# Head-mixing attention: the per-tile loop in another order, a VectorE operand in PSUM, half of a product on GpSimd

## Chip, core and metric

One core of one Trainium2 chip. The metric is the device time of one execution in microseconds (us), median over runs. The whole kernel is four attention layers and four feed-forward layers over one residual stream of 2048 tokens by 256 values; only the loop of the first attention layer changes.

## What is computed

The first layer mixes heads within a token. Each token's 256 values are 16 heads of 16; every head of the query attends to the 16 heads of the context at the same token:

```python
x = x + _L0_xattn_ref(_layernorm(x, axis=-1), ctx_1024, ctx_1024, ...)

def _L0_xattn_ref(Q, K, V, Wq, bq, Wk, bk, Wv, bv, Wo, bo):
    Qr = Q.reshape(B, L, H, HEAD_DIM)        # H = HEAD_DIM = 16
    ...
    Q_ = Qr @ Wq + bq                        # 16 -> 64
    K_ = Kr @ Wk + bk
    V_ = Vr @ Wv + bv
    scores = jnp.einsum('blhk,blgk->blhg', Q_, K_) / jnp.sqrt(jnp.float32(D_K))
    attn = jax.nn.softmax(scores, axis=-1)
    x = jnp.einsum('blhg,blgv->blhv', attn, V_)
    x = x.reshape(B, L, H * D_V)
    return x @ Wo + bo
```

So a token has 16 x 16 scores, each a sum over 16 products once the weights are folded into the query.

## The kernel before

`build` calls `setup`, then eight sublayers one after the other, with a barrier of all engines between them. `head_mix_attention` is the first. Its first block folds the weights: the projected query of a token becomes `QX`, 16 heads of 17 values (`W17`; the 17th is a bias of that head's scores), the context stays as it is (`CT`), and GpSimd makes a copy of it with head and dimension exchanged (`CI`, line 397). The output weights are folded to `WF`, and the bias is added to `X` ahead of the loop.

The second block is the loop over 16 tiles (`NT`) of 128 tokens, one token per partition. The steps of tile t, each on one engine:

- `dve_products1` (line 469, VectorE): `prod1`, the 16 x 16 x 16 = 4096 products of query and context, both operands in SBUF.
- `pe_scores` (line 525, TensorE): 32 transposing matmuls against the identity, 16 for each of two 128-column halves, which sum over the 16 dimensions in PSUM (`pS`). ScalarE copies the sum to SBUF (`ST`, line 569), and `pe_back` (line 533) turns it back with two transposes (`pB`).
- `dve_softmax` (VectorE): adds the bias of `QX` (480), takes the maximum (484), subtracts it (485); ScalarE takes the exponential (`ex`, 574); VectorE sums it (487), inverts the sum (488), scales (489) and makes `prod2` (492), 4096 products of weight and context, both operands in SBUF.
- `pe_mix` (TensorE): 32 transposing matmuls sum over g (`pU`, 541); ScalarE copies the sum (`UT`, 579); two matmuls against `WF` (547) give `pY`; `dve_add` (499) adds that to `X`.

Each buffer has two halves, and semaphores hold the order. Nothing plans it: every engine takes its instructions in the order in which the functions `_` at the end write them. VectorE takes products1(t+1), softmax(t), add(t-1) for a tile; TensorE scores(t+1), back(t+1), mix(t) with its projection; ScalarE exp(t), copy of scores t+1, copy of mix t. The middle of the loop is a hardware loop (`Fori`) over pairs of tiles, with the first and last tiles written out. GpSimd has nothing to do here.

The matmul's first argument is the output, the second the stationary operand, the third the moving one; rows of the profile show output, moving, stationary. A matmul of f32 that isn't a transpose shows as two instructions.

## Time and profile before

| | us |
|---|---|
| median of 3 runs | 2202.05 (2200.43 to 2205.87) |
| the profiled execution's own time | 2202.38 |
| its span, first to last instruction | 2200.7 |
| the changed loop in it, first product to last add | 70.2 to 278.5 |

The profile is one execution: each row names an engine, a line of the kernel, output and inputs, a count and a duration. In the timeline a row is a stretch of equal instructions with its start, and in brackets the idle time ahead of it and what ended it. The difference of two start times on one engine, the pitch, can be shorter than the duration, since an engine takes an independent instruction before the one ahead has quite ended. The layers after the loop start behind a barrier and don't touch its buffers.

### The profile page before, as it was taken

The numbers are of one execution on the slowest core, as the hardware profiler recorded it, in microseconds if no ns is written. First come the engines' busy times: TensorE is split into PE (matmuls) and PEld (weight loads), VectorE is DVE, ScalarE is ACT, GpSimd is POOL, SyncE is SP. The second block draws the span as 40 slices with busy tenths as digits, with TensorE's granted clock in tenths as the row PEclk, the third lists the DMA queues.
The fourth block names the chain that finished last, engine by engine and source line by source line (L and its number), as shares of the span: only waits on it lengthen the run. The fifth ranks groups of instructions, "written<-read, shape, count | busy, mean of one in ns | idle before, by whom it ended". The sixth has DMA issues, their size and how long they took to land. (4 is left out here: it accounts for less than half of the span.)

```text
span 2200.7 us, 24034 instructions
## 1 busy us (share of the span) xinstructions
PE 1642.5 (75%) x7935; PEld 1001.0 (45%) x7940; DVE 1130.2 (51%) x1995; ACT 681.2 (31%) x1162; POOL 329.8 (15%) x386
## 2 busy tenths in 40 slices
PE   4778726977889439999763799974999673059997
PEld 3677613763223225666541222234555453036665
DVE  3899766458998351111552788845122365730111
ACT  2000024032777272222232266643222221012221
POOL 2000021023000015311420100000000340013332
PEclk7989867987989759999986699997999895569999
DMA  4000010000000431111225522001000215004441
GB/s 137 0 0 0 0 41 0 13 10 1 1 1 1 165 119 45 45 44 39 72 97 195 110 59 59 1 23 31 0 0 0 81 39 143 30 20 115 114 115 19
DMA packets 109042, 109.34 MB, mean 50 GB/s; under 512 B 35393, under 2 KB 90497, under 8 KB 108705
## 3 DMA queue, kind: packets, MB, share of 16 engines
q1 hardware_dynamic: 99184, 90.37, 13.8%
q0 software_dynamic: 9776, 17.93, 3.8%
q8 instruction: 46, 0.75, 0.1%
q14 instruction: 36, 0.29, 0.0%
HBM read 79.67 MB, written 28.31 MB: 49 GB/s over the span
## 5 line engine op out<-in xcount | busy, mean ns | idle before, releaser
L827 ACT ACTIVATE m_PT<-m_pst 128x1024 f32<-128x1024 f32 x128 | 127.8, 1023 | 121.7 <-PE m_pst L768 121.7
L852 DVE TENSOR_REDUCE m_m<-m_ring 128x1 f32<-128x512 f32 x256 | 157.2, 680 | 15.2 <-PE m_ring L721 13.0
L1123 DVE TENSOR_REDUCE r_mx<-r_ring 128x2 f32<-128x1024 f32 x128 | 151.6, 1217 | 11.4 <-PE r_ring L1001 8.9
L1099 ACT ACTIVATE r_PT<-r_pst 128x512 f32<-128x512 f32 x256 | 136.1, 607 | 66.2 <-PE r_pst L1047 66.1
L721 PE MATMUL m_ring<-m_KA,m_QA 97*128 97x512 bf16 x256 | 95.4, 422 | 53.7 <-DMA m_QA<-m_ones 43.9
L3104 DVE TENSOR_TENSOR ee_y<-ee_py,e_b 128x256 f32<-128x256 f32 x32 | 13.6, 424 | 218.0 <-PE ee_py L3046 218.0
L2243 DVE TENSOR_TENSOR ce_av<-ce_gl,ce_pu 128x512 f32<-128x512 f32 x40 | 27.5, 687 | 181.8 <-ACT ce_gl L2211 181.8
L3036 PE MATMUL ee_ps<-ee_xgT,e_W 128*128 128x512 f32 x256 | 113.3, 601 | 0.9 <-ACT ee_xgT L3074 0.9
L3046 PE MATMUL ee_py<-e_W,ee_hid 128*128 128x256 f32 x512 | 112.6, 381 | 1.2 <-ACT ee_hid L3082 0.8
L3046 PEld LDWEIGHTS ee_py<-e_W,ee_hid 128*128 128x128 f32 x512 | 96.6, 190 | 16.4 <-issue 1.8
L541 PE MATMUL h_pU<-ident,h_prod 128*128 128x128 f32 x512 | 75.8, 320 | 30.2 <-DVE h_prod L492 30.2
L3082 ACT ACTIVATE ee_hid<-ee_ps,e_b 128x512 f32<-128x512 f32 x64 | 44.0, 687 | 167.4 <-PE ee_ps L3036 167.4
L541 PEld LDWEIGHTS h_pU<-ident,h_prod 128*128 128x128 f32 x512 | 72.0, 169 | 34.1 <-DVE h_prod L492 34.1
L2613 POOL COPY s_qT<-XNT 128x256 f32 x16 | 6.3, 396 | 519.0 <-DMA s_beta<-in_L_xattn_beta_dram 519.0
L721 PEld LDWEIGHTS m_ring<-m_KA,m_QA 97*128 97x128 bf16 x256 | 24.0, 100 | 125.2 <-DVE m_m L852 48.6
L768 PE MATMUL m_pst<-m_QA,m_KA 99*128 99x512 bf16 x256 | 78.9, 390 | 0.0
L2157 PE MATMUL ce_pg<-c_Wg,ce_xsT 128*128 x160 | 77.2, 606 | 0.4 <-issue 0.4
L3036 PEld LDWEIGHTS ee_ps<-ee_xgT,e_W 128*128 128x128 f32 x256 | 49.4, 193 | 60.2 <-issue 58.7
L2172 PE MATMUL ce_py<-c_Wd,ce_aT 128*128 x320 | 75.7, 379 | 0.8 <-ACT ce_aT L2215 0.8
L2157 PE MATMUL ce_pu<-c_Wu,ce_xsT 128*128 x160 | 75.3, 593 | 0.0
L1060 PE MATMUL r_pv<-r_PT,r_V 128*17 128x512 f32 x512 | 75.1, 661 | 0.2 <-ACT r_PT L1099 0.2
L3011 POOL DMA_INDIRECT out_dram<-ee_y,e_token x32 | 50.4, 1573 | 152.2 <-DVE ee_y L3106 150.0
(668 smaller groups left out, 3276.9 us busy)
## 6 DMA issues: line engine op xcount, KB each, us to landing
e_W<-in_L_ffn_W_dram SPq DMA_DIRECT2D x16, 1024.0 KB, 10.0
m_q_rows<-m_pieces SPq DMA_DIRECT2D x24, 256.0 KB
m_k_rows<-m_pieces SPq DMA_DIRECT2D x24, 256.0 KB
m_QA<-m_q_rows SPq DMA_DIRECT2D x16, 384.0 KB
m_KA<-m_k_rows SPq DMA_DIRECT2D x16, 384.0 KB
c_results_by_slot<-ce_ys SPq DMA_DIRECT2D x40, 128.0 KB, 1.7
c_Wg<-in_L_ffn_Wg_dram SPq DMA_DIRECT2D x1, 4096.0 KB, 15.0
c_Wu<-in_L_ffn_Wu_dram SPq DMA_DIRECT2D x1, 4096.0 KB, 25.1
```

What stands on the lines that cost most here:

```text
L541: ins = pe.matmul(pU[:, r, c * P:(c + 1) * P], prod2[:, r, g, c * P:(c + 1) * P], k.ident[:], start=g == 0, stop=g == H - 1, is_transpose= ...
L721: pe.matmul(bank(at), QA[0:SR, b % 2, h, qt * P:(qt + 1) * P], KA[0:SR, b % 2, h, :], start=True, stop=True).then_inc(ring_full, 1)
L768: ins = pe.matmul(pst[:, n % 2, kc * S:(kc + 1) * S], KA[0:R, b % 2, h, (2 * p + kc) * P:(2 * p + kc + 1) * P], QA[0:R, b % 2, h, :], star ...
L827: act.activation(PT[:, p, j, :, :].rearrange("p a s -> p (a s)"), pst[:, n % 2, :], ACT.Exp, scale=0.25).then_inc(exp_done, 1)
L852: v.tensor_reduce(m[:, Q % 2, n % 4, n // 4:n // 4 + 1], bank(at), AX.X, ALU.max).then_inc(ring_free, 1)
L1060: ins = pe.matmul(pv[j * 32:j * 32 + W17, :], V[:, Q // 4 * GT + kc, Q % 4 * HQ + j, :], PT[:, kc, j, :], start=kc == 0, stop=kc == GT - 1)
L1099: act.activation(PT[:, kc, j, :], pst[:, n % 3, :], ACT.Exp, scale=0.25).then_inc(exp_done, 1)
L1123: v.tensor_reduce(mx[:, Q % 2, qt, 2 * pair:2 * pair + 2], ring[:, at % 2, :, :], AX.X, ALU.max).then_inc(place_free, 1)
L2157: ins = pe.matmul(bank[:, j, :], xsT[:, j, c * P:(c + 1) * P], W[:, bass.ds(e, 1), c, :].squeeze(1), start=c == 0, stop=c == NC - 1)
L2172: ins = pe.matmul(py[:, 0:D], aT[:, j, f * P:(f + 1) * P], Wd[:, bass.ds(e, 1), f, :].squeeze(1), start=f == 0, stop=f == NF - 1)
L3036: ins = pe.matmul(ps[:, f % 4, :], W1[:, j, c, f * P:(f + 1) * P], xgT[:, j, c, :], start=c == 0, stop=c == NC - 1)
L3046: ins = pe.matmul(py[:, sb % 2, 0:D], hid[:, f, sb * P:(sb + 1) * P], W2[:, j, f, :], start=f == 0, stop=f == NF - 1)
```

## The change

Only the second block of `head_mix_attention` is rewritten.

- The first product is split by dimension: VectorE makes dimensions 0 to 7 (`VH = 8`), GpSimd dimensions 8 to 15, in an instruction of its own for each tile. VectorE reads the query for it from PSUM, where ScalarE copies it ahead (`up`, `act_query_up`); GpSimd reads it from SBUF.
- `ex` moves from SBUF to PSUM; scaling and the second product read it there. The buffers `pS`, `pB`, `pU`, `pY` take a bank for both halves in place of one for each, and each writer waits for the other half's reader.
- The bias isn't added by VectorE any more: for each of the two halves TensorE adds it with a matmul of the identity (stationary) and the bias, repeated over g (moving), on top of the transpose. Maximum and subtraction read `pB`.
- VectorE's order becomes centre(t) (maximum, subtraction), products1(t+1), mix(t), add(t-1). TensorE's becomes mix(t-1), scores(t+1), project(t-1), back(t+1). ScalarE's becomes exp(t), copy of mix t-1, copy of scores t+1, query copy t+2.
- All 16 tiles are written out; there is no hardware loop.

```diff
--- before.py
+++ after.py
@@ -444,158 +444,192 @@
...
+        VH = 8
         with ExitStack() as inner:
...
-            ex = k.sbuf("h_ex", [P, 2, H, H], FP32, inner)
...
-            pS = k.psum("h_pS", [P, 2, GN], FP32, inner)
-            pB = k.psum("h_pB", [P, 2, GN], FP32, inner)
-            pU = k.psum("h_pU", [P, 2, GN], FP32, inner)
-            pY = k.psum("h_pY", [P, 2, GN], FP32, inner)
+            up = k.psum("h_up", [P, 2, GN], FP32, inner)
+            pS = k.psum("h_pS", [P, 2, NC * P], FP32, inner)
+            pB = k.psum("h_pB", [P, 2, H, H], FP32, inner)
+            ex = k.psum("h_ex", [P, 2, H, H], FP32, inner)
+            pU = k.psum("h_pU", [P, 2, NC * P], FP32, inner)
+            pY = k.psum("h_pY", [P, 2, D], FP32, inner)
...
-            def dve_products1(v, t, r):
-
-                v.wait_ge(sumT, t + 1)
-                v.wait_ge(by_dim, NT)
-                v.tensor_tensor(prod1[:, r, :, :].rearrange("p i (h g) -> p i h g", h=H),
...
+            def over_heads(x, i0, i1):
+                return x[:, i0:i1, :].unsqueeze(2).broadcast_to([P, i1 - i0, H, H])
+            def by_heads(x, i0, i1):
+                return x[:, :, i0:i1].rearrange("p h i -> p i h").unsqueeze(3).broadcast_to([P, i1 - i0, H, H])
+            def dve_products1(v, t):
+                r = t % 2
+                if t == 0:
+                    v.wait_ge(by_dim, NT)
+                v.wait_ge(query_up, t + 1)
+                if t >= 2:
+                    v.wait_ge(sumT, t - 1)
+                v.tensor_tensor(prod1[:, r, 0:VH, :].rearrange("p i (h g) -> p i h g", h=H),
+                                by_heads(up[:, r, 0:H * W17].rearrange("p (h w) -> p h w", w=W17), 0, VH),
+                                over_heads(CI[:, t, :, :], 0, VH), ALU.mult).then_inc(prod1_ready, 1)
...
+            def dve_centre(v, t):
+                r = t % 2
                 v.wait_ge(back, t + 1)
+                v.tensor_reduce(rows[:, r, 0, :], pB[:, r, :, :], AX.X, ALU.max).then_inc(step, 1)
+                v.wait_ge(step, t * 4 + 1)
+                v.tensor_tensor(sc[:, r, :, :], pB[:, r, :, :], rows[:, r, 0, :].unsqueeze(2).broadcast_to([P, H, H]),
+                                ALU.subtract).then_inc(centred, 1)
...
                 v.wait_ge(exp_done, t + 1)
-                v.tensor_tensor(sc[:, r, :, :], pB[:, r, 0:H * H].rearrange("p (h g) -> p h g", h=H),
-                                QX[:, bass.ds(t, 1), :, HD:W17].squeeze(1).broadcast_to([P, H, H]),
-                                ALU.add).then_inc(scored, 1)
-                v.wait_ge(scored, t + 3)
...
+                v.tensor_reduce(rows[:, r, 1, :], ex[:, r, :, :], AX.X, ALU.add).then_inc(step, 1)
+                v.wait_ge(step, t * 4 + 2)
+                v.reciprocal(rows[:, r, 1, :], rows[:, r, 1, :]).then_inc(step, 1)
+                v.wait_ge(step, t * 4 + 3)
+                v.tensor_tensor(ex[:, r, :, :], ex[:, r, :, :], rows[:, r, 1, :].unsqueeze(2).broadcast_to([P, H, H]),
+                                ALU.mult).then_inc(step, 1)
+                v.wait_ge(step, t * 4 + 4)
+                if t >= 2:
+                    v.wait_ge(mixT, t - 1)
                 v.tensor_tensor(prod2[:, r, :, :].rearrange("p g (h i) -> p g h i", h=H),
                                 ex[:, r, :, :].rearrange("p h g -> p g h").unsqueeze(3).broadcast_to([P, H, H, HD]),
...
+                                CT[:, t, :].rearrange("p (g i) -> p g i", i=HD).unsqueeze(2).broadcast_to([P, H, H, HD]),
+                                ALU.mult).then_inc(prod2_ready, 1)
...
+                v.tensor_tensor(k.X[:, t, :], k.X[:, t, :], pY[:, t % 2, :], ALU.add).then_inc(added, 1)
...
-                with v.Fori(0, NT // 2 - 1) as i:
-                    for j in range(2):
-                        t = i * 2 + j + 1
-                        dve_products1(v, t + 1, j)
-                        dve_softmax(v, t, 1 - j)
-                        dve_add(v, t - 1, j)
...
+                dve_products1(v, 0)
+                for t in range(NT):
+                    dve_centre(v, t)
+                    if t + 1 < NT:
+                        dve_products1(v, t + 1)
+                    dve_mix(v, t)
+                    if t >= 1:
+                        dve_add(v, t - 1)
+                dve_add(v, NT - 1)
+            @block.gpsimd
+            def _(pool):
+                for t in range(NT):
+                    if t >= 2:
+                        pool.wait_ge(sumT, t - 1)
+                    pool.tensor_tensor(prod1[:, t % 2, VH:HD, :].rearrange("p i (h g) -> p i h g", h=H),
+                                       by_heads(QX[:, t, :, :], VH, HD), over_heads(CI[:, t, :, :], VH, HD),
+                                       ALU.mult).then_inc(prod1_rest, 1)
...
+            def pe_scores(pe, t):
+                r = t % 2
                 pe.wait_ge(prod1_ready, t + 1)
+                pe.wait_ge(prod1_rest, t + 1)
+                if t >= 1:
+                    pe.wait_ge(sumT_kept, t)
+                for c in range(NC):
+                    cols = slice(c * P, (c + 1) * P)
+                    for i in range(HD):
+                        ins = pe.matmul(pS[:, r, cols], prod1[:, r, i, cols], k.ident[:], start=i == 0, stop=i == HD - 1,
+                                        is_transpose=True)
+                ins.then_inc(sumT, 1)
+            def pe_back(pe, t):
                 pe.wait_ge(sumT_kept, t + 1)
+                if t >= 1:
+                    pe.wait_ge(centred, t)
                 for c in range(NC):
...
-                    ins = pe.transpose(pB[:, r, c * P:(c + 1) * P], ST[:, r, c * P:(c + 1) * P], k.ident[:])
+                    heads = slice(8 * c, 8 * (c + 1))
+                    out = pB[:, t % 2, heads, :].rearrange("p h g -> p (h g)")
+                    pe.matmul(out, ST[:, t % 2, c * P:(c + 1) * P], k.ident[:], start=True, stop=False, is_transpose=True)
+                    ins = pe.matmul(out, k.ident[:], QX[:, t, heads, HD:W17].broadcast_to([P, 8, H]), start=False, stop=True)
                 ins.then_inc(back, 1)
...
+            def pe_mix(pe, t):
+                r = t % 2
                 pe.wait_ge(prod2_ready, t + 1)
...
+                if t >= 1:
+                    pe.wait_ge(mixT_kept, t)
                 for c in range(NC):
                     for g in range(H):
                         ins = pe.matmul(pU[:, r, c * P:(c + 1) * P], prod2[:, r, g, c * P:(c + 1) * P], k.ident[:],
                                         start=g == 0, stop=g == H - 1, is_transpose=True)
                 ins.then_inc(mixT, 1)
-                pe.wait_ge(mixT_kept, t + 3)
...
+            def pe_project(pe, t):
+                pe.wait_ge(mixT_kept, t + 1)
+                if t >= 1:
+                    pe.wait_ge(added, t)
                 for c in range(NC):
...
+                    ins = pe.matmul(pY[:, t % 2, :], UT[:, t % 2, c * P:(c + 1) * P], WF[:, c, :],
                                     start=c == 0, stop=c == NC - 1)
                 ins.then_inc(projected2, 1)
             @block.tensor
             def _(pe):
...
-                with pe.Fori(0, NT // 2 - 1) as i:
...
-                        t = i * 2 + j
-                        pe_scores(pe, t + 1, 1 - j)
-                        pe_back(pe, t + 1, 1 - j)
-                        pe_mix(pe, t, j)
...
+                pe_scores(pe, 0)
+                pe_back(pe, 0)
+                for t in range(NT):
+                    if t >= 1:
+                        pe_mix(pe, t - 1)
+                    if t + 1 < NT:
+                        pe_scores(pe, t + 1)
+                    if t >= 1:
+                        pe_project(pe, t - 1)
+                    if t + 1 < NT:
+                        pe_back(pe, t + 1)
+                pe_mix(pe, NT - 1)
+                pe_project(pe, NT - 1)
+            def act_query_up(act, t):
+                if t >= 2:
+                    act.wait_ge(prod1_ready, t - 1)
+                act.copy(up[:, t % 2, 0:H * W17], QX[:, t, :, :].rearrange("p h w -> p (h w)")).then_inc(query_up, 1)
+            def act_scores(act, t):
+                act.wait_ge(sumT, t + 1)
+                if t >= 2:
+                    act.wait_ge(back, t - 1)
+                act.copy(ST[:, t % 2, :], pS[:, t % 2, :]).then_inc(sumT_kept, 1)
+            def act_exp(act, t):
                 act.wait_ge(centred, t + 1)
+                if t >= 2:
+                    act.wait_ge(prod2_ready, t - 1)
+                act.activation(ex[:, t % 2, :, :].rearrange("p h g -> p (h g)"),
+                               sc[:, t % 2, :, :].rearrange("p h g -> p (h g)"), ACT.Exp, scale=0.125).then_inc(exp_done, 1)
+            def act_mix(act, t):
                 act.wait_ge(mixT, t + 1)
...
+                if t >= 2:
+                    act.wait_ge(projected2, t - 1)
+                act.copy(UT[:, t % 2, :], pU[:, t % 2, :]).then_inc(mixT_kept, 1)
             @block.scalar
             def _(act):
                 act.preload_act_table(ACT.Exp)
...
+                act_query_up(act, 0)
+                act_query_up(act, 1)
+                act_scores(act, 0)
+                for t in range(NT):
+                    act_exp(act, t)
+                    if t >= 1:
+                        act_mix(act, t - 1)
+                    if t + 1 < NT:
+                        act_scores(act, t + 1)
+                    if t + 2 < NT:
+                        act_query_up(act, t + 2)
+                act_mix(act, NT - 1)
```

VectorE, in the part written out at the start of the loop before: two first products, the softmax of tile 0 and its second product (names: output, inputs; the count x2 is of equal rows).

```order
L469 TENSOR_TENSOR h_prod<-h_QX,h_CI 128x4096 x2
L480 TENSOR_TENSOR h_sc<-h_pB,h_QX 128x256
L484 TENSOR_REDUCE h_rows<-h_sc 128x16
L485 TENSOR_TENSOR h_sc<-h_sc,h_rows 128x256
L487 TENSOR_REDUCE h_rows<-h_ex 128x16
L488 RECIPROCAL h_rows<-h_rows 128x16
L489 TENSOR_TENSOR h_ex<-h_ex,h_rows 128x256
L492 TENSOR_TENSOR h_prod<-h_ex,h_CT 128x4096
```

VectorE, tile 1 of the changed kernel, with the first product of tile 2 and the add of tile 0:

```order
L487 TENSOR_REDUCE h_rows<-h_pB 128x16
L489 TENSOR_TENSOR h_sc<-h_pB,h_rows 128x256
L480 TENSOR_TENSOR h_prod<-h_up,h_CI 128x2048
L495 TENSOR_REDUCE h_rows<-h_ex 128x16
L497 RECIPROCAL h_rows<-h_rows 128x16
L499 TENSOR_TENSOR h_ex<-h_ex,h_rows 128x256
L504 TENSOR_TENSOR h_prod<-h_ex,h_CT 128x4096
L511 TENSOR_TENSOR X<-X,h_pY 128x256
```

The bias add is gone, the first product has 2048 columns in place of 4096, and it stands between the subtraction and the sum that needs ScalarE's exponential.

TensorE, a tile inside the hardware loop before:

```order
L525 MATMUL h_pS<-ident,h_prod 128x128 x32
L530 REGISTER_ALU
L533 MATMUL h_pB<-ident,h_ST 128x128 x2
L537 REGISTER_ALU
L541 MATMUL h_pU<-ident,h_prod 128x128 x32
L544 REGISTER_ALU
L547 MATMUL h_pY<-h_WF,h_UT 128x256 x2
```

TensorE, a tile of the changed kernel:

```order
L565 MATMUL h_pU<-ident,h_prod 128x128 x32
L543 MATMUL h_pS<-ident,h_prod 128x128 x32
L574 MATMUL h_pY<-h_WF,h_UT 128x256 x2
L554 MATMUL h_pB<-ident,h_ST 128x128
L555 MATMUL h_pB<-h_QX,ident 128x128
L554 MATMUL h_pB<-ident,h_ST 128x128
L555 MATMUL h_pB<-h_QX,ident 128x128
```

The two chains of 32 now stand next to each other, so that each of ScalarE's two copies has other matmuls beside it, and the two bias matmuls are new.

## Rows read from the trace of the kernel before

**Rows 1.** Windows: stretch, length, busy PE, PEld, DVE, ACT, POOL; TensorE clock; DMA.

```profile
92.40:254.00 161.60, 129.26 (x945) 117.64 (x944) 150.07 (x124) 15.78 (x41) 0.00 (x0) 0.93 0.00 0
104.74:117.14 12.40, 9.53 (x69) 8.73 (x67) 11.62 (x11) 0.79 (x2) 0.00 (x0) 0.86 0.00 0
```

**Rows 2.** Timeline of VectorE, one tile: start, duration (us), engine, line, operation.

```profile
99.81 0.41 DVE L499 TENSOR_TENSOR X<-X,h_pY 128x256 f32 x1
100.14 4.42 DVE L469 TENSOR_TENSOR h_prod<-h_QX,h_CI 128x4096 f32 x1
104.47 0.41 DVE L480 TENSOR_TENSOR h_sc<-h_pB,h_QX 128x256 f32<-128x256 f32 x1
104.92 0.42 DVE L484 TENSOR_REDUCE h_rows<-h_sc 128x16 f32<-128x256 f32 x1
105.38 0.42 DVE L485 TENSOR_TENSOR h_sc<-h_sc,h_rows 128x256 f32<-128x256 f32 x1
106.28 0.42 DVE L487 TENSOR_REDUCE h_rows<-h_ex 128x16 f32<-128x256 f32 x1 [0.48 <-ACT h_ex L574]
...
107.57 4.42 DVE L492 TENSOR_TENSOR h_prod<-h_ex,h_CT 128x4096 f32<-128x4096 f32 x1
111.91 0.41 DVE L499 TENSOR_TENSOR X<-X,h_pY 128x256 f32 x1
```

**Rows 3.** Timeline of VectorE at the start of the loop, which is written out before too.

```profile
80.64 0.42 DVE L480 TENSOR_TENSOR h_sc<-h_pB,h_QX 128x256 f32<-128x256 f32 x1 [1.69 <-PE h_pB L533]
...
82.46 0.42 DVE L487 TENSOR_REDUCE h_rows<-h_ex 128x16 f32<-128x256 f32 x1 [0.48 <-ACT h_ex L574]
...
83.66 4.43 DVE L492 TENSOR_TENSOR h_prod<-h_ex,h_CT 128x4096 f32<-128x4096 f32 x1
```

**Rows 4.** Timeline of TensorE's matmuls, first tile, then two tiles of the middle.

```profile
74.68 5.02 PE L525 MATMUL h_pS<-ident,h_prod 128*128 128x128 f32 x32 [5.64 <-DVE h_prod L469]
...
88.14 5.12 PE L541 MATMUL h_pU<-ident,h_prod 128*128 128x128 f32 x32 [3.04 <-DVE h_prod L492]
...
99.94 3.71 PE L541 MATMUL h_pU<-ident,h_prod 128*128 128x128 f32 x32 [0.70 <-DVE h_prod L492]
104.12 1.13 PE L547 MATMUL h_pY<-h_WF,h_UT 128*128 128x256 f32 x4 [0.46 <-ACT h_UT L579]
105.08 3.66 PE L525 MATMUL h_pS<-ident,h_prod 128*128 128x128 f32 x32
...
112.05 5.11 PE L541 MATMUL h_pU<-ident,h_prod 128*128 128x128 f32 x32 [2.41 <-DVE h_prod L492]
```

**Rows 5.** Windows: f32 matmuls of 136 columns in the LoRA layer, warm.

```profile
1511.40:1515.40 4.00, 4.00 (x37) 4.00 (x37) 0.80 (x5) 1.65 (x5) 1.00 0.02 4
```

**Rows 6.** Timeline of all engines in the rotary attention: a GpSimd product beside VectorE.

```profile
540.78 8.86 POOL L972 TENSOR_TENSOR X<-X,r_bo 128x4096 f32<-128x4096 f32 x1
...
542.95 0.69 DVE L1131 TENSOR_TENSOR r_QA<-r_ring,r_QA 128x512 f16<-128x512 f32 x1
```

**Rows 7.** Groups by line, VectorE: count, busy us, mean ns; L414 ran beside GpSimd's L397.

```profile
L1131 DVE TENSOR_TENSOR r_QA<-r_ring,r_QA 128x512 f16<-128x512 f32 x16 | 10.9, 681 | 0.2
L480 DVE TENSOR_TENSOR h_sc<-h_pB,h_QX 128x256 f32<-128x256 f32 x16 | 6.7, 417 | 1.7 <-PE h_pB L533 1.7
L414 DVE TENSOR_TENSOR h_BD<-h_M,h_own 128x272 f32<-128x272 f32 x2 | 1.6, 848 | 0.3 <-DVE h_M L410 0.3
```

**Rows 8.** Groups by line, GpSimd: a copy with exchanged axes, a plain one.

```profile
L397 POOL COPY h_CI<-h_CT 128x256 f32<-128x256 f32 x16 | 9.3, 634 | 0.0
...
L2613 POOL COPY s_qT<-XNT 128x256 f32 x16 | 6.3, 396 | 519.0 <-DMA s_beta<-in_L_xattn_beta_dram 519.0
```

**Rows 9.** Timeline of all engines at the end of the loop.

```profile
270.23 6.21 PE L541 MATMUL h_pU<-ident,h_prod 128*128 128x128 f32 x32 [4.84 <-DVE h_prod L492]
...
276.90 1.13 PE L547 MATMUL h_pY<-h_WF,h_UT 128*128 128x256 f32 x4 [0.46 <-ACT h_UT L579]
278.07 0.42 DVE L499 TENSOR_TENSOR X<-X,h_pY 128x256 f32<-128x256 f32 x1 [7.56 <-PE h_pY L547]
```

More of the change, by code:

```diff
@@ L445, in _ @@
                     ins.then_inc(projected, 1)
-        (prod1_ready, sumT, sumT_kept, back, scored, centred, exp_done, prod2_ready, mixT, mixT_kept, projected2,
-         added, step) = (k.sem("h2_" + s) for s in (
-             "prod1_ready", "sumT", "sumT_kept", "back", "scored", "centred", "exp_done", "prod2_ready", "mixT",
-             "mixT_kept", "projected", "added", "step"))
+        (prod1_ready, prod1_rest, query_up, sumT, sumT_kept, back, centred, exp_done, prod2_ready, mixT, mixT_kept,
+         projected2, added, step) = (k.sem("h2_" + s) for s in (
+             "prod1_ready", "prod1_rest", "query_up", "sumT", "sumT_kept", "back", "centred", "exp_done", "prod2_ready",
+             "mixT", "mixT_kept", "projected", "added", "step"))
+        VH = 8
         with ExitStack() as inner:
@@ L522, in pe_scores @@
+            def pe_back(pe, t):
                 pe.wait_ge(sumT_kept, t + 1)
+                if t >= 1:
+                    pe.wait_ge(centred, t)
                 for c in range(NC):
-                    for i in range(HD):
-                        ins = pe.matmul(pS[:, r, c * P:(c + 1) * P], prod1[:, r, i, c * P:(c + 1) * P], k.ident[:],
-                                        start=i == 0, stop=i == HD - 1, is_transpose=True)
-                ins.then_inc(sumT, 1)
-            def pe_back(pe, t, r):
-                pe.wait_ge(sumT_kept, t + 3)
-                pe.wait_ge(scored, t + 1)
-                for c in range(NC):
-                    ins = pe.transpose(pB[:, r, c * P:(c + 1) * P], ST[:, r, c * P:(c + 1) * P], k.ident[:])
+                    heads = slice(8 * c, 8 * (c + 1))
+                    out = pB[:, t % 2, heads, :].rearrange("p h g -> p (h g)")
+                    pe.matmul(out, ST[:, t % 2, c * P:(c + 1) * P], k.ident[:], start=True, stop=False, is_transpose=True)
+                    ins = pe.matmul(out, k.ident[:], QX[:, t, heads, HD:W17].broadcast_to([P, 8, H]), start=False, stop=True)
@@ L552, in _ @@
             def _(pe):
-                pe.sem_inc(added, 2)
-                pe_scores(pe, 0, 0)
-                pe_back(pe, 0, 0)
-                with pe.Fori(0, NT // 2 - 1) as i:
-                    for j in range(2):
-                        t = i * 2 + j
-                        pe_scores(pe, t + 1, 1 - j)
-                        pe_back(pe, t + 1, 1 - j)
-                        pe_mix(pe, t, j)
-                pe_scores(pe, NT - 1, 1)
-                pe_back(pe, NT - 1, 1)
-                pe_mix(pe, NT - 2, 0)
@@ L583, in _ @@
                 act.preload_act_table(ACT.Exp)
-                act.sem_inc(sumT_kept, 2)
-                act.sem_inc(exp_done, 2)
-                act.sem_inc(mixT_kept, 2)
-                act_scores(act, 0, 0)
-                with act.Fori(0, NT // 2 - 1) as i:
-                    for j in range(2):
-                        t = i * 2 + j
-                        act_exp(act, t, j)
-                        act_scores(act, t + 1, 1 - j)
-                        act_mix(act, t, j)
-                act_exp(act, NT - 2, 0)
-                act_scores(act, NT - 1, 1)
-                act_mix(act, NT - 2, 0)
-                act_exp(act, NT - 1, 1)
-                act_mix(act, NT - 1, 1)
+                act_query_up(act, 0)
[10 more added lines that the diff above has]
+                act_mix(act, NT - 1)
 def attend_heads(k, name, pairs, q_rows, k_rows, V, O, woT, bo, mask_row=None):
```

46 lines of the change are left out of this document (3 added, 43 removed).

## The prediction

> **What bounds the kernel now.** I first cut the time into stretches to see which engine fills the loop: in its middle 161.6 us VectorE is busy for 150.1, TensorE's matmuls for 129.3, ScalarE for 15.8 and GpSimd for nothing [rows 1]. Then I read VectorE's own timeline for one tile [rows 2]. From one add to the next it takes 12.10 us, and there is one gap: 0.48 us in which it waits for ScalarE's exponential. The other pitches (start to start) are 0.33 after the add, 4.33 after the first product, 0.45 after the bias add, 0.46 after the maximum, 0.90 from the subtraction to the sum (the gap is in it), 1.29 from the sum to the second product, 4.34 after that; together 12.10. From the second product of tile 0 to that of tile 15 TensorE's mixes start 88.14 and 270.23 [rows 4, 9], 12.14 a tile. TensorE waits for VectorE ahead of each mix (0.70, then 2.41 us) and for ScalarE's copies; it follows. So the loop costs what VectorE takes for a tile, and a microsecond off VectorE's tile is some 15 us off the kernel, until another engine comes up to it. What stands behind the loop is separated by a barrier and only moves.
>
> **VectorE's tile after the change.** The price of an element comes from two products: (4.42 - 0.42) us over 4096 - 256 columns is 1.04 ns [rows 2]. Half of the first product leaves, 2048 x 1.04 = 2.13 us, and its pitch becomes 2.20. The bias add leaves, 0.45. The half product now stands between subtraction and sum, so the exponential has 2.2 us to be made in and the pitch there falls from 0.90 to the 0.33 of independent work, 0.57 less. Outside the hardware loop the pitch from sum to second product is 1.20 in place of 1.29 [rows 3]. The tile is then 0.45 (maximum) + 0.33 (subtraction) + 2.20 + 1.20 + 4.34 + 0.33 = **8.85 us**, 3.25 less. If that cover over the exponential were gone, 0.57 us would come back.
>
> **PSUM as an operand.** The bias add, with one operand in PSUM, takes 417 ns, and the subtraction with both in SBUF 0.42 us [rows 2, 7]. So PSUM costs nothing and brings nothing by itself for a contiguous read. What it buys is the room beside GpSimd. Two small SBUF-SBUF products of 272 columns that ran beside GpSimd's copy took 848 ns each, about twice the 0.44 that 272 columns are worth at the price above; a product with one operand in PSUM took 0.69 us in the middle of an 8.86 us GpSimd product, against a mean of 681 ns [rows 6, 7]. In the new loop no VectorE instruction reads two operands from SBUF, so I charge no contention. The Trainium skill has a rule against the move: "VectorE: DVE Perf Modes", section "Rules for kernel authors", says to take PSUM operands at the slowest rate or to copy them to SBUF if much is to be done with them. By it `ex` would better stay in SBUF; but the two rows above have the same rate either way, so the sum doesn't change by it.
>
> **GpSimd.** Half of its 4096-column product, 8.86 / 2, is 4.43 us [rows 6] for 2048. The read here is permuted: its copy with exchanged axes takes 634 ns where a plain one takes 396 [rows 8], a factor of 1.6, which gives an upper bound of 7.1 us. Both are under 8.85, and with two halves of `prod1` it may start two tiles ahead, so it is hidden. Only tile 0 shows it: the half made by GpSimd is ready at about 70.2 + 4.4, when the whole product was ready before (74.7); at the upper bound 2.7 us later.
>
> **TensorE's tile.** A chain of 32 transposes takes 3.66 us at the full clock, less the tail of its last matmul 0.109 us each, so 64 take 7.0. The projection takes 0.96 (104.12 to 105.08) [rows 4]. The bias matmuls are new: two f32 products of 128 columns, which are four instructions of 4.00 / 37 = 0.108 us [rows 5], 0.43 us; with the two transposes 0.65. Sum 8.6 us of 8.85. The ScalarE copies no longer stop it, since other matmuls stand between. The order matters as well: from the end of prod2(t-1) mix, scores, projection and back give 7.0 + 0.96 + 0.65 + 0.25 of latency = 8.9 us until centre(t+1) can start, and VectorE asks for it after 0.25 + 8.85 = 9.1. So TensorE arrives with **0.2 us to spare**; that is the thinnest cover in this sum. ScalarE has four instructions a tile; the wait for a copy is 0.46 us now [rows 4], so they are under 2 us, all beside other work.
>
> **The clock.** After a wait of 2.41 us a mix took 5.11 us, after 0.70 us 3.71 [rows 4], and the granted clock was 0.86 over that tile and 0.93 over the loop [rows 1], which is time at the lower level, 1.2 GHz, mixed into time at 2.4. In the new order TensorE waits some 0.25 us a tile, so I take it at the full level once it runs. At the start it is cold: 5.02 for the first scores.
>
> **The sum.** VectorE's first centring was at 80.64 [rows 3]; with the bias matmuls 81.07. The product of tile 1 is now made behind it and ends at 81.07 + 0.78 + 2.28 = 84.1. TensorE stood idle for 3 us, so its scores(1) at the cold 5.02 end at 89.2, the copy takes 0.46 and back 0.9: centring of tile 1 at 90.5 (VectorE would have been ready at 89.7). Then 14 tiles of 8.85 to 214.4, and the last one, without a product and with the exponential bare, 0.45 + 0.90 + 1.20 + 4.43 = 7.0, to 221.4. The tail was 278.49 - 270.17 = 8.3 (from the end of the last product, 0.06 ahead of its mix) with a mix of 6.21 after 4.84 us of idleness [rows 9]; now the idle time is about 2.4 us and the mix 5.11, so 7.2, to 228.6. For chains that run cold after tile 1 I add 1.5 us (5.12 - 3.66, once): 230.1. Before it was 278.5, so 48.4 us go. From the profiled execution's 2202.38 (0.33 above the median of the runs) that gives **2154.0 us**. Bounds of this case: no cold extra and the tail at 3.71 give 2151; GpSimd's late start 2157; the 0.2 us of cover missed by 0.3 a tile another 4. I put 2148 to 2161 on it.
>
> **Rivals.**
> - *TensorE becomes the bound.* For: 8.6 of 8.85 us, no slack for a cold stretch. Its work at a mean clock of 0.93 [rows 1] is 9.25 us a tile, 6 us over the loop, 2160; at 0.86 it is 10.0, and 16 us, 2170. Against: a bound engine doesn't idle, and idleness came before the slow chains. [...]
> - *GpSimd becomes the bound.* It would need more than 8.85 us for its half, twice its plain price. At 10 us the time is 2171, at 11.5 it is 2194. Against: the factor of 1.6 of the permuted copy stays below.
> - *The other side: the port is held against every VectorE instruction.* If GpSimd's 4.43 us locked VectorE out even from reads of one SBUF operand, a tile would be 8.85 + 4.43 = 13.3, 1.14 more than now, 17 us, 2219. It decides once more than 3.3 us a tile are blocked. Against: the one product that ran beside GpSimd's was not slowed [rows 6]. The Trainium skill's "SBUF — State Buffer", section "Who interferes with whom", makes the lock exclusive and whole, but only against two SBUF inputs or the two-port modes.
> - *The repeated read from PSUM is slow.* Both products read PSUM with each value repeated 16 times, the query and the weights with a stride besides. No row shows such a read. At twice the price per element 6144 elements cost 6.4 us a tile, 2250; it decides at 1.5 times.
> - *It doesn't do what it says.* The split only pays if TensorE takes both halves in time; if back(t+1) came 3 us late each tile, the time would be within 0.3% of now. The sum above has 0.2 us to spare, so 3 us late is far.
>
> **How the numbers follow.** The sum's case 0.68; TensorE the bound 0.17; GpSimd the bound 0.06; the lock 0.03; PSUM reads 0.04; nothing gained 0.02. The range takes the sum's case, most of TensorE's and the little that lies below: 2147 to 2172. A measurement tells about 0.3% here, 6.6 us. The cases that save more than that are 0.91, within it 0.02, slower 0.07.
>
> **What would show it.** Right: VectorE's second products 8.8 to 9.0 us apart, no idle time ahead of the sum, 4.42 us for the second and 2.28 for the first product; GpSimd 16 times 4.4 to 7.1 us; TensorE waiting ahead of mix by under 0.5 us at a clock near 1.00; the loop ending at about 230. Wrong: a VectorE wait for `pB` ahead of the maximum in most tiles (TensorE bounds), a TensorE wait for GpSimd's half, products over 2.3 and 4.5 us (port or PSUM).

## The result and the profile after

The changed kernel takes **2151.7 us** (median of 4 runs, 2150.32 to 2155.81), against 2201.49 for the kernel before on the same chip: a ratio of 0.9773 (0.9754 to 0.9792). The forecast was 2154.0 in 2147 to 2172. Its profiled execution took 2151.34 with a span of 2149.6; the one before took 2202.38, 51.0 more. The loop ends at 227.71 where it ended at 278.49, 50.8 earlier. So the whole difference lies in this loop; what follows it only moved.

The windows of the changed kernel, in the same columns as [rows 1], are the first thing to read:

```profile
92.40:205.00 112.60, 111.01 (x943) 106.75 (x942) 110.85 (x101) 18.14 (x51) 47.63 (x13) 1.00 0.00 1
70.00:228.00 158.00, 144.05 (x1184) 137.22 (x1184) 140.07 (x129) 24.21 (x65) 62.01 (x16) 0.98 0.00 1
```

Before, VectorE was busy for 93% of the middle of the loop, TensorE's matmuls for 80% at a granted clock of 0.93, and GpSimd for nothing. Now VectorE and TensorE are both busy for more than 98%, GpSimd for 42%, and the clock is 1.00, the level of 2.4 GHz throughout. That is the picture of a loop in which two engines take almost the same time; which of them sets it, this view can't say.

The timeline can. Here are the changed kernel's first tiles, a steady tile and the end, all engines, with start and duration in us; they answer to [rows 2, 3, 4, 9]:

```profile
70.30 1.28 ACT L620 ACT_TABLE_LOAD   x1 [28.64 <-PEq L351]
70.33 7.67 POOL L530 TENSOR_TENSOR h_prod<-h_QX,h_CI 128x2048 f32<-128x2048 f32 x2 [18.40 <-SPq L452]
71.59 0.71 ACT L597 COPY h_up<-h_QX 128x272 f32<-128x272 f32 x2
72.09 2.29 DVE L480 TENSOR_TENSOR h_prod<-h_up,h_CI 128x2048 f32<-128x2048 f32 x1 [2.07 <-ACT h_up L597]
...
74.43 5.12 PE L543 MATMUL h_pS<-ident,h_prod 128*128 128x128 f32 x32 [4.90 <-DVE h_prod L480]
...
80.94 0.42 DVE L487 TENSOR_REDUCE h_rows<-h_pB 128x16 f32<-128x256 f32 x1 [6.57 <-PE h_pB L555]
...
84.08 5.38 PE L543 MATMUL h_pS<-ident,h_prod 128*128 128x128 f32 x32 [3.17 <-DVE h_prod L480]
...
90.84 0.42 DVE L487 TENSOR_REDUCE h_rows<-h_pB 128x16 f32<-128x256 f32 x1 [1.27 <-PE h_pB L555]
...
117.24 3.48 PEld L565 LDWEIGHTS h_pU<-ident,h_prod 128*128 128x128 f32 x32 [0.32 <-DVE h_prod L504]
117.25 3.71 PE L565 MATMUL h_pU<-ident,h_prod 128*128 128x128 f32 x32
117.44 0.42 DVE L487 TENSOR_REDUCE h_rows<-h_pB 128x16 f32<-128x256 f32 x1
117.89 0.42 DVE L489 TENSOR_TENSOR h_sc<-h_pB,h_rows 128x256 f32<-128x256 f32 x1
118.23 2.28 DVE L480 TENSOR_TENSOR h_prod<-h_up,h_CI 128x2048 f32<-128x2048 f32 x1
118.34 0.39 ACT L609 ACTIVATE h_ex<-h_sc 128x256 f32<-128x256 f32 x1 [2.05 <-DVE h_sc L489]
120.42 0.42 DVE L495 TENSOR_REDUCE h_rows<-h_ex 128x16 f32<-128x256 f32 x1
...
120.79 3.66 PE L543 MATMUL h_pS<-ident,h_prod 128*128 128x128 f32 x32
120.88 0.25 DVE L497 RECIPROCAL h_rows<-h_rows 128x16 f32<-128x16 f32 x1
...
121.16 0.43 DVE L499 TENSOR_TENSOR h_ex<-h_ex,h_rows 128x256 f32<-128x256 f32 x1
121.63 4.42 DVE L504 TENSOR_TENSOR h_prod<-h_ex,h_CT 128x4096 f32<-128x4096 f32 x1
...
124.53 3.89 POOL L530 TENSOR_TENSOR h_prod<-h_QX,h_CI 128x2048 f32<-128x2048 f32 x1 [4.98 <-PE h_pS L543]
...
125.59 0.39 PE L555 MATMUL h_pB<-h_QX,ident 128*128 128x128 f32 x2
125.97 0.41 DVE L511 TENSOR_TENSOR X<-X,h_pY 128x256 f32<-128x256 f32 x1
126.11 3.48 PEld L565 LDWEIGHTS h_pU<-ident,h_prod 128*128 128x128 f32 x32 [0.32 <-DVE h_prod L504]
...
126.30 0.42 DVE L487 TENSOR_REDUCE h_rows<-h_pB 128x16 f32<-128x256 f32 x1
...
221.95 3.71 PE L565 MATMUL h_pU<-ident,h_prod 128*128 128x128 f32 x32 [1.91 <-DVE h_prod L504]
...
227.29 0.42 DVE L511 TENSOR_TENSOR X<-X,h_pY 128x256 f32<-128x256 f32 x1 [5.07 <-PE h_pY L574]
```

Follow VectorE from 117.44 to 126.30: **8.86 us for a tile**, with no wait written behind any of its rows. Its pitches are 0.45, 0.34, 2.19, 0.46, 0.28, 0.47, 4.34 and 0.33. ScalarE's exponential (118.34 to 118.73) lies under the half product, which ends at 120.51. TensorE is the engine that waits, 0.32 us ahead of each mix, for VectorE's second product. But the matmul that completes `pB` ends at 125.59 + 0.39 = 125.98, and VectorE asks for it at 126.30. VectorE sets the pace, and TensorE has 0.3 us to spare.

GpSimd works two tiles ahead. What it starts at 124.53, when scores of one tile have freed a half of `prod1`, is wanted by the scores after the next. It has about 10 us more than it needs.

The groups by line of the changed kernel, which answer to [rows 7]; columns are count, busy us, mean ns, idle time before:

```profile
L504 DVE TENSOR_TENSOR h_prod<-h_ex,h_CT 128x4096 f32<-128x4096 f32 x16 | 70.8, 4424 | 0.6
L530 POOL TENSOR_TENSOR h_prod<-h_QX,h_CI 128x2048 f32<-128x2048 f32 x16 | 62.0, 3878 | 85.4 <-PE h_pS L543 67.0 <-SPq L452 18.4
...
L480 DVE TENSOR_TENSOR h_prod<-h_up,h_CI 128x2048 f32<-128x2048 f32 x16 | 36.5, 2280 | 2.1 <-ACT h_up L597 2.1
```

No product is slower than its columns are worth, although the sixteen GpSimd products run beside VectorE's second product.

### The profile page after: what moved, and what is told of

Its sections match the earlier page's. It is cut to its first block and busy times, and to the rows that moved or that the text cites. A ratio compares the mean times of both kernels' runs of the same rounds, so it can differ in the third digit from the quotient of the medians.

```text
span 2149.6 us, 23921 instructions
## 1 busy us (share of the span) xinstructions
PE 1624.2 (76%) x7999; PEld 991.7 (46%) x8004; DVE 1088.7 (51%) x1979; ACT 685.7 (32%) x1178; POOL 391.5 (18%) x402
## 5 line engine op out<-in xcount | busy, mean ns | idle before, releaser
L530 POOL TENSOR_TENSOR h_prod<-h_QX,h_CI 128x2048 f32<-128x2048 f32 x16 | 62.0, 3878 | 85.4 <-PE h_pS L543 67.0
L2162 POOL DMA_INDIRECT ce_xs<-c_normalised_rows,c_token x40 | 41.6, 1041 | 181.3 <-PE ce_px L2180 135.5
```

The costliest lines, as they stand in the source:

```text
L530: pool.tensor_tensor(prod1[:, t % 2, VH:HD, :].rearrange("p i (h g) -> p i h g", h=H), by_heads(QX[:, t, :, :], VH, HD), over_heads(CI[:, ...
```

## The experiments

The theory: VectorE bounds the loop at 8.86 us a tile, with TensorE close behind; the change gains because half of the first product leaves VectorE, and it may run on GpSimd because the operands in PSUM keep VectorE off what the two share. The rivals: the placement in PSUM is itself the gain, or does nothing (the order alone pays); TensorE, when it waits more, falls to the low clock and comes late; contention is a sharing of speed and not a lock; TensorE bounds the loop already. The kernel before, run in each of the three batches, took 2202.48, 2202.17 and 2204.0. Every ratio is to that of its batch.

**Both operands back in SBUF, the split kept.** `e1_sbuf` undoes the placement, and with it ScalarE's copies of the query, which nothing reads any more:

```
-            ex = k.psum("h_ex", [P, 2, H, H], FP32, inner)
+            ex = k.sbuf("h_ex", [P, 2, H, H], FP32, inner)
-            up = k.psum("h_up", [P, 2, GN], FP32, inner)
-                v.wait_ge(query_up, t + 1)
-                                by_heads(up[:, r, 0:H * W17].rearrange("p (h w) -> p h w", w=W17), 0, VH),
+                                by_heads(QX[:, t, :, :], 0, VH),
-                act_query_up(act, 0)
...
```

> The changed kernel with the query and ex read from SBUF again, GpSimd's half kept, so that VectorE's two products and its scaling read two SBUF operands. Theory (the shared port is held for a whole instruction against two SBUF inputs): GpSimd's half becomes ready to run while the second product runs, waits for its end, then blocks the next first product until it is done, some 2.9 us a tile. Period 11.8 us in place of 8.86, time about 2196 us. Rival (the two share the port at half rate each): up to 3.9 us a tile, both instructions longer, about 2210. Rival (the port doesn't matter, PSUM is idle decoration): 2152.

It took 2187.97 (2186.43 to 2189.98), ratio 0.9937 (0.9917 to 0.9957). The mixes are 10.3 to 12.6 us apart, in the mean 11.49 (from 94.64 to 244.00, 13 tiles). Expected were 11.8 and 2196: the mechanism came as expected, 0.3 us a tile and 8 us in total smaller. The timeline of one tile, VectorE and GpSimd:

```profile
123.75 4.43 DVE L502 TENSOR_TENSOR h_prod<-h_ex,h_CT 128x4096 f32<-128x4096 f32 x1
...
126.50 5.41 POOL L528 TENSOR_TENSOR h_prod<-h_QX,h_CI 128x2048 f32<-128x2048 f32 x1 [6.00 <-PE h_pS L541]
...
128.10 0.41 DVE L509 TENSOR_TENSOR X<-X,h_pY 128x256 f32<-128x256 f32 x1
...
128.43 0.42 DVE L485 TENSOR_REDUCE h_rows<-h_pB 128x16 f32<-128x256 f32 x1
...
129.22 4.83 DVE L478 TENSOR_TENSOR h_prod<-h_QX,h_CI 128x2048 f32<-128x2048 f32 x1
...
133.98 0.41 DVE L493 TENSOR_REDUCE h_rows<-h_ex 128x16 f32<-128x256 f32 x1
```

Read the ends, not the durations. GpSimd's product is issued at 126.50 while VectorE's second product runs to 128.17; it ends at 131.91, which is 3.74 after that, 0.14 less than its plain duration of 3.88. VectorE's half product is issued at 129.22 and ends at 134.05, 2.14 after GpSimd's end, 0.14 less than its plain 2.28. So neither made more than 0.14 us of headway while the other ran: the exclusion covers the whole instruction, and **the time spent blocked stands inside the blocked instruction's duration**, not in a wait. A lock makes 4.83 of 2.28 here, and no row of the profile calls it idle. The add and the maximum between the two went through GpSimd's product untouched (0.41 and 0.42); the add reads one operand from SBUF and one from PSUM, the maximum reads PSUM alone. This fits the exclusive lock that the Trainium skill describes in "SBUF — State Buffer", section "Who interferes with whom", and speaks against a sharing of speed. That the placement does nothing falls too: it is worth 36 us with the split.

In two of three tiles it goes as above: the half product is held for 4.83 - 2.28 = 2.55, and 8.86 + 2.55 = 11.41 is VectorE's tile. In the third TensorE comes late, with a chain of scores of 5.38 us instead of 3.71 (145.54, after a wait of 2.17). GpSimd then starts after the second product, takes its plain 3.87 and holds the half product to 3.74 only, but VectorE waits 0.80 for `pY` and 0.24 for `pB`, and its tile is 11.5 all the same. So the lock makes all but 0.1 of the longer tile, an estimate from these rows.

**The whole first product on VectorE, with PSUM and without.** `e2_all_dve` takes the split away, `e3_all_dve_sbuf` the split and the placement, so that only the new order, the bias matmuls and the loop written out remain:

```
-        VH = 8
+        VH = HD
-            @block.gpsimd
-            def _(pool):
...
-                pe.wait_ge(prod1_rest, t + 1)
```

> The changed kernel without GpSimd: VectorE makes all 16 dimensions of the first product, still from PSUM. Theory (VectorE's tile is the loop, the split is worth 2048 columns): period 8.86 + 2.13 = 11.0, time 2152 + 32 = 2184, so that the split is 32 of the 50 us and order, bias and written-out code are the other 18. Rival (the order is the whole gain since the old one left TensorE waiting): under 2160. Rival (TensorE, idle 2.3 us a tile again, falls to the low clock and comes late): over 2190.

> As the run before, but query and ex in SBUF: no GpSimd in the loop, no PSUM operand in the products. Theory (PSUM by itself costs and brings nothing): the same as that run, 2184, within 3 us. Rival (PSUM reads are what made the tile shorter): 10 us or more slower. Rival (they cost a little): 2 to 5 us faster.

`e2_all_dve` took 2188.97 (2187.22 to 2193.79), ratio 0.994 (0.9921 to 0.9959), and `e3_all_dve_sbuf` 2182.06 (2177.69 to 2186.04), ratio 0.9918 (0.9896 to 0.9939). The mixes are 10.997 us apart in the one and 10.99 in the other, as expected, but the first total is 5 us above the 2184 expected, and the two are 7 us apart instead of within 3. First the one with operands in PSUM, groups and then the timeline's last mix; then the one in SBUF, with the scores of a middle tile:

```profile
L504 DVE TENSOR_TENSOR h_prod<-h_ex,h_CT 128x4096 f32<-128x4096 f32 x16 | 70.8, 4424 | 0.6
L480 DVE TENSOR_TENSOR h_prod<-h_up,h_CI 128x4096 f32<-128x4096 f32 x16 | 70.6, 4415 | 2.1 <-ACT h_up L587 2.1
...
259.09 5.38 PE L555 MATMUL h_pU<-ident,h_prod 128*128 128x128 f32 x32 [1.91 <-DVE h_prod L504]
```

```profile
L502 DVE TENSOR_TENSOR h_prod<-h_ex,h_CT 128x4096 f32<-128x4096 f32 x16 | 70.8, 4425 | 0.5
L478 DVE TENSOR_TENSOR h_prod<-h_QX,h_CI 128x4096 f32<-128x4096 f32 x16 | 70.7, 4416 | 0.3 <-PEq L351 0.3
...
154.23 3.71 PE L531 MATMUL h_pS<-ident,h_prod 128*128 128x128 f32 x32 [1.75 <-DVE h_prod L478]
```

4415 against 4416 ns, 4424 against 4425: a product with a repeated, strided operand costs the same from PSUM as from SBUF. The rule in the Trainium skill's "VectorE: DVE Perf Modes", section "Rules for kernel authors", that PSUM operands go at the slowest rate, makes no difference for these f32 products. Of the 7 us by which the PSUM version is the slower one, 5.8 lie at the two ends of its loop; the rest is less than the spread of the runs. Its first product starts at 72.77 and not at 70.04, since it waits 2.07 us for a table load and a copy on ScalarE; with the slower chains behind that, its first mix starts 4.1 us later (97.90 against 93.79). Its last mix took 5.38 against 3.71, 1.7 us more.

The rival of a cold TensorE falls here as well. TensorE waits 1.75 us ahead of the scores of each middle tile, and the chain still takes 3.71; the granted clock of the middle (92.40 to 205.00) is 1.00 in `e3_all_dve_sbuf` and 0.98 in `e2_all_dve`.

So the 50 us split in two: 20 are the order, the moved bias add and the loop written out (before to `e3_all_dve_sbuf`), 30 are the split onto GpSimd, which needs the placement. A middle tile of VectorE is 1.11 us shorter without the split (12.10 to 10.99), and the prediction's terms for this, 0.45 for the bias, 0.57 for the cover over the exponential and 0.09 for the hardware loop, add up to the same. Of these only the bias was changed by itself (`e8_bias_dve`, below). The cover is read from the traces: VectorE waited 12.7 us in all for the exponential before and 0.5 in `e3_all_dve_sbuf`. The hardware loop and the other bank layout weren't tried apart. The split without the placement loses 6 (2187.97 against 2182.06): it is then worse than no split.

**Which operand has to be in PSUM.** `e5_ex_sbuf` moves only `ex` back, `e6_up_sbuf` only the query, each by its part of the first diff above.

> The changed kernel with only ex in SBUF again (the second product and the scaling read two SBUF operands; the first product still has its query in PSUM). Theory (exclusive lock, only between GpSimd and an instruction with two SBUF inputs): GpSimd's part is asked for while the second product runs, waits some 1.5 us for its end, and then runs beside the add, the maximum, the subtraction and the first product, none of which it can block; only the scaling may wait some tenths. Period 8.9 to 9.1 us, time 2152 to 2156. Rival (any sharing slows both by what they overlap): 1.5 us a tile, 2175.

> The changed kernel with only the query read from SBUF by the first product; ex stays in PSUM. Theory: GpSimd starts at once beside the second product and is still running when the first product of the next tile comes, which waits for it, about 0.9 to 1.3 us a tile. Period 9.8 to 10.2 us, time 2165 to 2172. Rival (what matters is the long second product alone): period 8.86, 2152.

`e5_ex_sbuf` took 2153.31 (2152.39 to 2156.93), ratio 0.9783 (0.9765 to 0.98), with 8.86 a tile; this is not to be told from the changed kernel's 0.9773. `e6_up_sbuf` took 2167.29 (2163.65 to 2171.54), ratio 0.9836 (0.9819 to 0.9854), with 9.87 a tile. The timelines, first of `e5_ex_sbuf`, then of `e6_up_sbuf`:

```profile
140.38 4.42 DVE L504 TENSOR_TENSOR h_prod<-h_ex,h_CT 128x4096 f32<-128x4096 f32 x1
143.30 5.26 POOL L530 TENSOR_TENSOR h_prod<-h_QX,h_CI 128x2048 f32<-128x2048 f32 x1 [3.60 <-PE h_pS L543]
...
145.85 2.28 DVE L480 TENSOR_TENSOR h_prod<-h_up,h_CI 128x2048 f32<-128x2048 f32 x1
```

```profile
144.57 3.88 POOL L528 TENSOR_TENSOR h_prod<-h_QX,h_CI 128x2048 f32<-128x2048 f32 x1 [6.00 <-PE h_pS L541]
...
147.31 3.29 DVE L478 TENSOR_TENSOR h_prod<-h_QX,h_CI 128x2048 f32<-128x2048 f32 x1
```

With `ex` in SBUF it is GpSimd that comes second and waits, until the second product ends at 144.80, and GpSimd has time. The two products read no buffer in common here (`ex` and `CT`, the query and `CI`), so it isn't a conflict over one buffer. VectorE's half product, with its query in PSUM, then runs beside GpSimd's in its plain 2.28. With the query in SBUF it is VectorE that comes second: issued at 147.31, held until GpSimd ends at 148.45, and 1.0 us on the path in every tile. The same kind of conflict costs nothing in the one kernel and 14 us in the other, by who comes second. The 11.49 of `e1_sbuf` is more than the two apart, since the wait of the one pushes GpSimd's end further into the product of the other.

**A quarter of the first product on VectorE.** `e4_vh4` asks how far TensorE is behind:

```
-        VH = 8
+        VH = 4
```

> The changed kernel with VH = 4: VectorE makes 4 dimensions, GpSimd 12. VectorE's tile would be 7.8 us, GpSimd's part 5.8. Theory (TensorE has 0.2 to 0.3 us to spare and becomes the bound): period about 8.55, time 2152 - 4 = 2147 to 2149. Rival (TensorE has more room than reckoned): period 7.8, 2137. Rival (GpSimd comes late for the scores): period over 8.86, 2155 or more.

2148.81 (2147.27 to 2156.31), ratio 0.9771 (0.9745 to 0.9798). VectorE's tile lost 1.07 us (2280 to 1215 ns); the period fell only from 8.86 to 8.52. Its windows and its waits from 90 us to the end of the loop:

```profile
92.40:205.00 112.60, 112.60 (x981) 110.62 (x980) 103.33 (x109) 18.54 (x52) 71.09 (x13) 1.00 0.01 1
...
DVE X L511 <- PE h_pY L574: 11.0, 15, 6.5
...
DVE h_rows L487 <- PE h_pB L555: 3.4, 14, 0.2
```

TensorE's matmuls fill the whole window, and now VectorE waits for `pY` and `pB` in every tile. So TensorE's own tile is 8.52 us, and it had **0.34 us to spare** in the changed kernel. As a total the gain of 14 x 0.34 = 4.8 us is near the spread of the runs, and the ratio doesn't tell the two kernels apart; the periods do. That GpSimd, with 12 dimensions, would come late falls: TensorE waits for it only once, ahead of the very first scores (they start at 75.95, not 74.43).

**TensorE's other order.** `e7_pe_order` lets the projection follow its mix and `back` its scores directly:

```
                     if t >= 1:
                         pe_mix(pe, t - 1)
+                        pe_project(pe, t - 1)
                     if t + 1 < NT:
                         pe_scores(pe, t + 1)
-                    if t >= 1:
-                        pe_project(pe, t - 1)
-                    if t + 1 < NT:
                         pe_back(pe, t + 1)
```

> The changed kernel with TensorE's old order: mix, projection, scores, back, so that each of ScalarE's two copies stands bare between two steps of TensorE. Theory (TensorE has 0.34 us to spare at a tile of 8.86, as the run with VH = 4 showed with 8.52): two waits of 0.5 to 0.7 us make its tile 9.5 to 9.9, and it becomes the bound; time 2161 to 2167. Rival (the copies are covered by TensorE's queue in any order): 2152.

2170.16 (2167.01 to 2174.58), ratio 0.9862 (0.9843 to 0.988), the period 9.93; the total is 3 us and the period 0.03 us above the upper end of what was expected. One tile of TensorE's matmuls:

```profile
135.60 1.13 PE L574 MATMUL h_pY<-h_WF,h_UT 128*128 128x256 f32 x4 [0.46 <-ACT h_UT L614]
136.57 3.66 PE L543 MATMUL h_pS<-ident,h_prod 128*128 128x128 f32 x32
140.69 0.33 PE L554 MATMUL h_pB<-ident,h_ST 128*128 128x128 f32 x1 [0.46 <-ACT h_ST L601]
...
141.41 3.66 PE L565 MATMUL h_pU<-ident,h_prod 128*128 128x128 f32 x32
```

The two waits of 0.46 us for ScalarE's copies, hidden in the changed order, now stand in each tile on the engine that had 0.34 to spare. The step after a chain starts 4.12 us after the chain's start (136.57 to 140.69), where it was 3.50 in the changed kernel (120.79 to 124.29). TensorE's own tile grows from 8.52 to 9.93, by 1.41; twice 0.6 of it is this. Less the 0.34, that is the 1.07 by which the period rose, and 14 x 1.07 = 15 us are what the interleaving on TensorE is worth once VectorE's tile is short; before the change TensorE waited 0.70 to 2.41 us a tile for VectorE [rows 4], so I'd expect little of it there, which wasn't tried.

**The bias on VectorE again.** `e8_bias_dve` drops the two bias matmuls and adds the bias in `pB` with one VectorE instruction:

```
-                    pe.matmul(out, ST[:, t % 2, c * P:(c + 1) * P], k.ident[:], start=True, stop=False, is_transpose=True)
-                    ins = pe.matmul(out, k.ident[:], QX[:, t, heads, HD:W17].broadcast_to([P, 8, H]), start=False, stop=True)
+                    ins = pe.transpose(out, ST[:, t % 2, c * P:(c + 1) * P], k.ident[:])
...
+                v.tensor_tensor(pB[:, r, :, :], pB[:, r, :, :], QX[:, t, :, HD:W17].broadcast_to([P, H, H]),
+                                ALU.add).then_inc(step, 1)
```

> The changed kernel with the bias added by VectorE, in place in pB, and without the two bias matmuls. Theory: VectorE's tile 8.86 + 0.45 = 9.31 us, TensorE's 8.1 and no matter; time 2152 + 6.5 = 2158. Rival (the bias matmuls delay pB by as much as they save): 2152.

2163.8 (2161.22 to 2166.98), ratio 0.9822 (0.9804 to 0.984). The period, 9.33, is the one expected; the total is 6 us above. In its profile the next layer's first transfer starts at 238.93, against 228.65 in the changed kernel: 15 x 0.47 = 7.0 us in the loop, 1.7 us at its start (first mix at 92.38, not 90.64), 1.5 us in the last mix (5.24, not 3.71); together 10.2. The 1.8 us between the medians' difference of 12.1 and the 10.3 of the profiles are less than the spread of the runs. The expectation had counted the loop alone.

**Both levers together.** With the add back on VectorE and a smaller share of the product there, TensorE's tile is the shorter one. `e9_bias_vh4` is the edit of `e8_bias_dve` with `VH = 4`, `e11_bias_vh3` with `VH = 3`.

> Bias on VectorE in place in pB, no bias matmuls, and VH = 4. Theory (each tile costs the larger of VectorE's and TensorE's time): VectorE 9.33 - 1.07 = 8.26, TensorE 8.52 - 0.43 = 8.1; period 8.26, loop 3.6 us shorter than with VH = 4 alone, 7 to 8 us shorter than the changed kernel; time 2144 to 2147. Rival (the chain from product to centring, not an engine's sum, sets the tile): no shorter than 8.5, 2149.

> As the run before with VH = 3: VectorE's tile 8.0, GpSimd's part 13 dimensions at 0.46 to 0.48 us, 6.2 us. Theory: TensorE bounds at 8.1, period 8.1, 1.5 to 2.5 us less than with VH = 4. Rival (GpSimd's part comes late, since it can start only when the scores of two tiles ahead are summed): a wait of TensorE for GpSimd and a period over 8.3.

> The changed kernel itself again, beside these: 2150 to 2154 us, as base for the differences of a few us.

`e9_bias_vh4` took 2147.05 (2144.12 to 2150.0), ratio 0.9746 (0.9727 to 0.9765), period 8.26. `e11_bias_vh3` took **2145.19** (2142.14 to 2147.58), ratio 0.974 (0.9721 to 0.9758), period 8.13, and TensorE is its bound: its matmuls fill the whole window below. The changed kernel itself, `e12_same`, took 2152.17 (2149.51 to 2156.13), ratio 0.9773 (0.9753 to 0.9794). The ranges of the last two don't touch: 7.0 us less, from the bias add back on VectorE and 3 of the product's 16 dimensions there and 13 on GpSimd, in place of 8 and 8. The windows and groups of `e11_bias_vh3`:

```profile
92.40:205.00 112.60, 112.60 (x972) 109.46 (x971) 109.24 (x123) 19.30 (x54) 75.97 (x13) 1.00 0.01 1
...
L533 POOL TENSOR_TENSOR h_prod<-h_QX,h_CI 128x3328 f32<-128x3328 f32 x16 | 98.9, 6188 | 42.3 <-PE h_pS L546 24.4 <-SPq L452 17.9
```

Three engines now have 8.13, 7.9 and 6.2 us of work in a tile of 8.13 (VectorE by its busy share, 109.24 of 112.60).

**GpSimd's price.** `e13_plain` gives GpSimd a contiguous operand in place of the query, which repeats each value 16 times. The kernel so leaves out half of the true first product, and serves for the duration alone.

> The changed kernel with another first operand for GpSimd's half: 2048 contiguous columns of the context in place of the query repeated 16 times (so the second half of the first product is another product). It measures why GpSimd's half took 3.88 us where half of the plain 4096-column product would be 4.43. Theory (an operand that repeats a column is cheaper to read): 4.4 to 4.5 us. Rival (operands don't matter, the long product was slowed by something else or the start-up is less than taken): 3.9 us. The loop's period stays 8.86 either way.

Its one execution took 2151.99, with a period of 8.86. Its group of GpSimd's product, against 3878 ns in the changed kernel:

```profile
L530 POOL TENSOR_TENSOR h_prod<-CTXT,h_CI 128x2048 f32<-128x2048 f32 x16 | 72.8, 4555 | 76.7 <-PE h_pS L543 57.3 <-SPq L452 19.4
```

GpSimd's product is cheaper by 0.68 us with the repeated operand, although that one is read with a stride and the contiguous one isn't. The forecast's 4.43 came from a plain product [rows 6], and near that is what a plain operand costs. With the repeated one a further column costs 1.80 ns: (5723 - 3878) / 1024 from the changed kernel's 2048 to the 3072 columns of `e4_vh4`, and from there (6188 - 5723) / 256 = 1.82 to the 3328 of `e11_bias_vh3`.

## Why the prediction was right

**VectorE's tile.** Forecast 8.85, measured 8.86, each of its six terms within 0.02 when taken alike: 0.45, 0.34, 2.19, 0.46 + 0.28 + 0.47 = 1.21, 4.34 and 0.33. The exponential is covered, and the bare one of the last tile costs 0.45, as forecast.

**TensorE's tile.** Forecast 8.6 with 0.2 to spare; `e4_vh4` shows 8.52 with 0.34. The 0.1 is the projection, 0.86 instead of 0.96 where it needn't wait for a copy. The rival that TensorE would be the bound needed a clock under 1.00. The clock was 1.00, with a wait of 0.32 us a tile. The forecast gave the shorter wait as the reason, but `e3_all_dve_sbuf` kept 1.00 with 1.75 us ahead of each scores, so the clock had more room than the prediction's two rows, 2.41 and 0.70, could show.

**PSUM.** "Costs nothing and brings nothing by itself": shown by `e2_all_dve` and `e3_all_dve_sbuf` for the repeated and strided reads that no row had shown. The rival that gave it double the price falls. "What it buys is the room beside GpSimd" is shown by `e1_sbuf`; but `e5_ex_sbuf` and `e6_up_sbuf` tell the two apart, and in this kernel only the query's operand has to be there. The prediction hadn't seen that: it took both placements as needed.

**GpSimd.** 3.88 us, below the lower bound of 4.43. The upper bound was 1.6 times the plain price, from a copy with exchanged axes, and nothing of that factor appeared: the price fell. Being far under 8.85 it didn't matter.

**Start and end.** First centring forecast at 81.07, measured 80.94; the second 90.5 and 90.84; the last 214.4 and 214.92. The prediction missed a wait, and that this did no harm is luck: VectorE's first product stands 2.07 us for ScalarE, which loads a table (1.28) and copies the query. It was covered by something the prediction named for another reason: GpSimd's first half, 70.33 to about 74.2, is as late as VectorE's, at 74.38. In `e2_all_dve`, without that cover, the first product is 2.7 us later than in `e3_all_dve_sbuf`. The loop's end was forecast at 230.1 and came at 227.71. Two terms were too large: the allowance of 1.5 for slow chains behind tile 1 (both mixes and scores of the next tiles took 3.66), and the last mix at 5.11 (it took 3.71, a granted clock at the upper level, after 1.91 us of idleness; in seven of the variants it took 5.14 to 5.38, so these 1.4 us fell by chance, as far as is known). Less the 0.5 by which the last centring was late, that is the 2.4 us by which the forecast missed.

**The lock as a loss.** The rival on the other side had a lock even against one SBUF operand. The sixteen GpSimd products beside unslowed second products exclude it. A lock against two SBUF operands is real, and its price was 0.5 us a tile more than doing without GpSimd (11.49 against 10.99).

## What to carry to other kernels

When work is given to GpSimd beside a bound VectorE, list every VectorE instruction with two SBUF operands that can meet it, and see which of the two would be issued second: as long as GpSimd has time to spare, only the meetings in which VectorE comes second cost, and they show as a longer duration and not as a wait. Moving one such operand to PSUM costs VectorE nothing per column, but the copy that fills PSUM needs cover at the loop's start. After a bound engine has been relieved, measure how far the next one is behind before giving away more: here it was 0.34 us, and the next step was to relieve that engine too.
